# Routed experts of the second feed-forward: gate and up with the weights stationary and 320 tokens moving, without the turns between

## The chip, the cores and the metric

The kernel runs on one core of a Trainium2 chip. The metric is the device time of one execution in microseconds (us), the median of three runs. The core has a tensor engine (PE; its weight loads are listed apart as PEld), a vector engine (DVE), a scalar engine (ACT), GpSimd (POOL) and a sync engine (SP) whose queue issues most DMAs. The engines run their own instruction streams in order and wait on semaphores that the others raise.

## The reference, cut to what matters

The whole program is four layers, each an attention-like part and a feed-forward part, over 4 x 512 = 2048 tokens of 128 features in float32. The change lies in the feed-forward part of the second layer, a mixture of 16 experts of which each token takes two. A token's place in its expert is its rank among the tokens that chose it, and an expert takes at most C = 320 of them:

```python
C = int(np.ceil(CAP_FACTOR * NK / E))      # 1.25 * 4096 / 16 = 320
vals, idx = jax.lax.top_k(probs, K)        # K = 2 of E = 16
expert_inputs = jnp.zeros((E, C, d), x.dtype).at[idx_flat, pos_c].add(x_pair)
# _mlp: jax.nn.silu(h @ wg) * (h @ wu) @ wd, with 176 hidden features
expert_outputs = jax.vmap(_mlp)(expert_inputs, w_gate, w_up, w_down)
gathered = expert_outputs[idx_flat, pos_c] * (vals_flat * within)[:, None]
output_tokens = gathered.reshape(N, K, d).sum(axis=1)
```

So each of 16 experts multiplies up to 320 tokens by a gate and an up matrix of 128 x 176, joins the two, and multiplies the result by a down matrix of 176 x 128.

## The kernel before, in words

Ahead of the stage POOL scatters the rows of all tokens into `expert_in`, a table in device memory with 320 rows for each expert. The stage works on pairs of experts (`NPAIR` = 8), since two experts have 640 rows, which are five tiles of 128 (`PT` = 5); the third tile of a pair is half one expert's and half the other's. Behind the stage the results lie in `expert_out`, and SP gathers them for the next part once every scatter of the two slots has landed (`y_stored`, L567 to L571).

Each tile goes through four steps on PE, all in float32, and each step's result is copied out of PSUM by another engine:

- `turn_in` (L1247): the tile is transposed; ACT's `copy_in` puts it into `xT_in`.
- `gate_and_up` (L692, the helper `mm`): 128 tokens are the stationary operand, the 352 columns of gate and up the moving one; the half tiles are two matmuls on 64 columns of the array each. ACT's `gate` takes the SiLU of the first 176, DVE's `hidden_rows` (L2579) multiplies by the others.
- `turn_hidden` (L1265): the product is transposed again, in two blocks; DVE's `copy_hidden` (L2587) copies both.
- `down` (L692): two matmuls into one result; ACT's `copy_out` writes `y_rows`, and POOL (L661) scatters the 128 rows into `expert_out`.

`run_tiles` sets the order on PE, ACT and DVE: in turn c come step one of tile c, step two of tile c-1, step three of tile c-2 and step four of tile c-3. The first ten turns are written out, the rest is a hardware loop of ten turns (`Fori`). ACT's helper `f` is L1654.

Tokens, gate and up, and down of a pair have two slots each. SP refills a slot for pair q as soon as pair q-2 has left it: tokens (L524) after the copies of its turned tiles, gate and up (L528) after its last product, down (L533) after its last copied result (`y1_ready`). All of a pair's loads raise one semaphore, `x_loaded`, and PE waits for the full count (`PAIR_LOADS`) ahead of the pair's first `turn_in`. DVE waits for the same count in `find_rows` (L2570), which reads the destinations of the rows.

Of the kernel before, what the change touches and what calls it, by code (L numbers as in the profile page):

```python
# [95 lines left out]
def build(nc, a, out):  # L96

    with ExitStack() as ctx:
# [51 lines left out]
        gate_up, down_ = sb("gate_up", [P, 2, 2, 2 * F1]), sb("down", [P, 2, 2, 2, D])  # L150
# [176 lines left out]
        PAIR_LOADS = 16 * 5  # L327
# [38 lines left out]
        SETUP = ("eye_b", "row_numbers", "logits1_0", "chosen1_0", "places1_0", "logits1_1", "chosen1_1", "places1_1", "hid1",  # L366
                 "logits1_2", "chosen1_2", "places1_2", "dt_rep", "a_neg", "conv_diag", "half_b", "wconv", "gap2", "apar", "apar_8")

        def run_tiles(engine, steps):

            per = 2 * PT

            def turn_of(u, begin):
                for c in range(per):
                    for k, step in enumerate(steps):
                        if step is None:
                            continue
                        if c >= k:
                            step(u, c - k, per * u + c - k, begin)
                        elif not begin:  # L380
                            step(u - 1, per + c - k, per * (u - 1) + per + c - k, False)

            turn_of(0, True)
            with engine.Fori(1, E1 // 4) as u:
                turn_of(u, False)
            last = E1 // 4 - 1
            for c in range(len(steps) - 1):
                for k, step in enumerate(steps):
                    if step is not None and k > c:
                        step(last, per + c - k, per * last + per + c - k, False)  # L390
# [5 lines left out]
        def _(sp):  # L396
# [290 lines left out]
        def _(pe):  # L687
# [544 lines left out]
            def tile(c):  # L1232

                p, j = divmod(c, PT)
                if j == PT // 2:
                    return ((slice(0, P // 2), p, 0), (slice(P // 2, P), p, 1))
# [1666 lines left out]
```

## Time and profile before

| | |
|---|---|
| median of three runs | 1132.84 us (1128.87 to 1138.29) |
| span of the profiled execution | 1131.2 us |
| PE busy | 1003.4 us, 89% of the span |
| DVE, ACT, POOL busy | 620.1, 533.9, 199.7 us |
| the stage on PE, first `turn_in` to the end of the last `down` | 613.00 to 680.83 us |

The profiled execution has its span listed and no time of its own around it; the median of the runs lies 1.6 us above that span. Times in the rows are microseconds from the span's start. "Granted clock" is the share of full speed at which PE ran.

### The profile page before, as it was taken

What the parts mean: (1) busy time and instruction counts of PE and PEld (TensorE: products, weight loads), DVE (VectorE), ACT (ScalarE), POOL (GpSimd) and SP (SyncE); (2) the same over time, 40 slices, a digit from 0 to 9 for tenths busy, and PEclk for the clock granted to TensorE, in tenths of its full rate; (3) what the DMA queues carried; (4) which work ended last, traced back from release to release, by engine and by line L of the source; (5) the groups of instructions that cost most, each with busy time, mean ns of one, the idle gap of its engine ahead of it and who ended that gap; (6) DMA issues with size and microseconds to landing.
All of it is one profiled execution on the core that took longest, in us unless ns stands there. A gap on an engine that the chain in (4) does not pass through costs nothing.

```text
span 1131.2 us, 11557 instructions
## 1 busy us (share of the span) xinstructions
PE 1003.4 (89%) x3694; PEld 435.2 (38%) x3694; DVE 620.1 (55%) x1160; ACT 533.9 (47%) x978; POOL 199.7 (18%) x176
## 2 busy tenths in 40 slices
PE   5799999999799999998877996867778999999896
PEld 2345555454222222332233663322224444444343
DVE  2222323332888878767334435379998544645573
ACT  4232223232367667766732442665665424464540
POOL 9100000000000000000274551256663000000000
PEclk9799999999899999999988997989999999999998
DMA  8630000030011211210012436000000211110032
GB/s 168 203 101 1 1 1 1 1 91 0 22 50 43 71 43 42 61 33 1 6 35 52 121 91 190 6 5 1 0 1 1 94 55 47 46 40 19 5 108 75
DMA packets 67020, 54.70 MB, mean 48 GB/s; under 512 B 18584, under 2 KB 58829, under 8 KB 66868
## 3 DMA queue, kind: packets, MB, share of 16 engines
q1 hardware_dynamic: 64660, 51.26, 16.0%
q0 software_dynamic: 2304, 2.76, 0.8%
q8 instruction: 28, 0.46, 0.2%
q14 instruction: 28, 0.23, 0.1%
HBM read 41.65 MB, written 13.77 MB: 49 GB/s over the span
## 4 chain that ended last, share of the span: by engine, by line
PE 71%; DVE 11%; ACT 6%; issue 6%; POOL 2%; DMA 2%; another core or an unknown queue 1%; DVEq 0%; SPq 0%; POOLq 0%; ACTq 0%
PE psum L692 68%; ACT sb_scr L1654 3%; DVE sb_scr L2338 3%; DVE sb_scr L2687 2%; DVE sb_scr L2696 2%; ACT sb_qstack L1654 1%; ACT psum L1654 1%; PE psum L1265 1%; PE psum L849 1%; POOL sb_qstack L626 1%; PE psum L1247 1%; POOL sb_scr L672 0%; DVE sb_scr L2213 0%; DVE sb_x L2189 0%
## 5 line engine op out<-in xcount | busy, mean ns | idle before, releaser
L1654 ACT ACTIVATE sb_scr<-psum 128x512 f32<-128x512 f32 (+3 forms) x640 | 318.6, 536 | 361.6 <-PE psum L692 305.5
L692 PE MATMUL psum<-sb_h,sb_wide 128*128 128x512 f32 x448 | 210.4, 599 | 0.8 <-ACT sb_scr L1654 0.8
L2338 DVE TENSOR_REDUCE sb_scr<-psum 128x2 f32<-128x1024 f32 x128 | 154.9, 1223 | 46.2 <-PE psum L692 45.5
L692 PE MATMUL psum<-sb_scr,sb_wide 128*128 128x512 f32 x256 | 126.3, 594 | 0.8 <-DVE sb_scr L2742 0.8
L692 PEld LDWEIGHTS psum<-sb_h,sb_wide 128*128 128x128 f32 x448 | 83.5, 193 | 93.1 <-issue 91.4
L692 PE MATMUL psum<-sb_kstack,sb_qstack 96*128 96x512 bf16 x256 | 98.4, 395 | 8.3 <-DVE sb_scr L2338 8.1
L2277 DVE TENSOR_SCALAR sb_scr<-psum,sb_b 128x512 f32<-128x512 f32 x48 | 34.6, 748 | 126.1 <-PE psum L692 126.1
L692 PE MATMUL psum<-sb_qstack,sb_kstack 128*128 128x512 bf16 x256 | 99.3, 394 | 3.9 <-ACT sb_scr L1654 2.8
L672 POOL TENSOR_TENSOR sb_scr<-sb_scr 128x512 f32<-128x512 f32 x64 | 83.0, 1302 | 91.7 <-ACT sb_scr L1654 46.0
L1654 ACT ACTIVATE sb_scr<-psum,sb_b 128x512 f32<-128x512 f32 x48 | 31.2, 684 | 137.1 <-PE psum L692 137.1
L643 POOL COPY sb_wide<-sb_wide 128x512 f32<-128x512 f32 x4 | 2.5, 618 | 511.2 <-ACT sb_scr L1654 511.2
L2732 DVE TENSOR_TENSOR sb_scr<-psum,sb_scr 128x512 f32<-128x512 f32 x64 | 44.0, 689 | 81.8 <-ACT sb_scr L1654 81.8
L2687 DVE TENSOR_TENSOR_SCAN sb_scr<-psum,sb_scr 128x512 f32<-128x512 f32 x64 | 77.9, 1218 | 13.9 <-ACT psum L1654 13.9
L692 PE MATMUL psum<-sb_scr,sb_v 128*32 128x512 f32 x512 | 71.3, 629 | 4.8 <-ACT sb_scr L1654 4.8
L692 PEld LDWEIGHTS psum<-sb_scr,sb_wide 128*128 128x128 f32 x256 | 48.0, 190 | 59.0 <-issue 45.6
L692 PE MATMUL psum<-sb_wparts,sb_pick 96*128 96x512 bf16 x128 | 40.7, 400 | 33.7 <-DVE sb_scr L2696 32.8
L692 PE MATMUL psum<-sb_scr,sb_eye 128*128 128x512 f32 x128 | 68.8, 621 | 0.0
L692 PEld LDWEIGHTS psum<-sb_qstack,sb_kstack 128*128 128x128 bf16 x256 | 25.0, 98 | 96.9 <-ACT sb_scr L1654 73.4
L683 POOL CAST sb_scr<-sb_scr 8x512 f32<-8x512 bf16 x4 | 3.1, 777 | 245.0 <-ACT sb_scr L1654 245.0
L661 POOL DMA_INDIRECT expert_out<-sb_scr,sb_row_at x40 | 38.9, 971 | 35.0 <-ACT sb_scr L1654 22.2
L2742 DVE TENSOR_TENSOR sb_scr<-sb_scr 128x512 f32<-128x512 f32 x64 | 43.5, 682 | 2.7 <-PE psum L692 2.6
L1654 ACT ACTIVATE psum<-sb_scr,sb_a_neg 128x512 f32<-128x512 f32 x64 | 43.8, 686 | 1.0 <-DVE sb_scr L2687 1.0
(274 smaller groups left out, 1291.1 us busy)
## 6 DMA issues: line engine op xcount, KB each, us to landing
sb_scr<-weight_rows SPq DMA_DIRECT2D x32, 256.0 KB
sb_qstack<-q_bounce SPq DMA_DIRECT2D x48, 96.0 KB
sb_kstack<-k_bounce SPq DMA_DIRECT2D x144, 32.0 KB
sb_scr<-pick_rows SPq DMA_DIRECT2D x8, 512.0 KB
expert_in<-sb_scr SPq DMA_DIRECT2D x4, 645.0 KB, 6.5
sb_scr<-expert_in SPq DMA_DIRECT2D x8, 322.5 KB
expert_out<-sb_scr SPq DMA_DIRECT2D x4, 512.0 KB, 4.9
sb_scr<-expert_out SPq DMA_DIRECT2D x8, 256.0 KB, 4.9
```

Source lines behind the costliest of these rows:

```text
L626: pool.memset(t, value).then_inc(sem("cleared"), 1)
L661: nc.gpsimd.indirect_dma_start(out=expert_out, out_offset=bass.IndirectOffsetOnAxis(ap=row_at[:, q % 2, j:j + 1], axis=0), in_=y_rows[:, q ...
L672: nc.gpsimd.tensor_tensor(drive[:, n % RB, :], dtx[:, b, :], bcast_b[:, n % RB, :], ALU.mult).then_inc(sem("drive_ready"), 1)
L692: return nc.tensor.matmul(out_, w, r, start=start, stop=stop, **kw)
L849: m = nc.tensor.transpose(psum[:, at, k * P:(k + 1) * P], probs0[:, t % 2, k * P:(k + 1) * P], eye[:])
L1654: return nc.scalar.activation(out_, in_, func, **kw)
L2277: v.tensor_scalar(hidden[:, c % 2, t, :], bank(t), b1[:, t, c:c + 1], 0.0, ALU.add, ALU.max).then_inc(sem("hid_dve"), 1)
L2338: v.reduce_max(headmax[:, g % 2, t:t + 2, j], banks, AX.X).then_inc(sem("maxed"), 1)
L2687: v.tensor_tensor_scan(state[:, i % RB, :], bank(4 + i % RD), drive[:, i % RB, :], 0.0, ALU.mult, ALU.add).then_inc(sem("scanned"), 1)
L2696: v.tensor_tensor(read[:, i % 2, :], bank(2 + i % RC), state[:, i % RB, :], ALU.mult).then_inc(sem("read_ready"), 1)
L2732: v.tensor_tensor(prod2[:, n % PROD2, :], bank(2 * (n % UP2) + 1), gact2[:, n % UP2, :], ALU.mult).then_inc(sem("prod2_ready"), 1)
L2742: v.tensor_tensor(hid2[:, n % HID2, :], spread2[:, at % SPREAD2, :], prod2[:, n % PROD2, :], ALU.mult).then_inc(sem("hid2_ready"), 1)
```

## The change

Gate and up are computed the other way round. An expert is one step (`NSTEP` = 16). PE turns the pair's tiles in (three in the first expert's step, two in the second's), and ACT copies 384 and 256 columns at once. Three matmuls then have weights as stationary operand and all 320 tokens of the expert as the moving one: gate's first 128 features, up's first 128, and one of 112 columns with the remaining 48 of gate and of up (16 cleared columns lie between, so that the up part begins at partition 64). Their results lie with features on the partitions, as `down` needs them, and the second transpose and its copy fall away. `down` goes over an expert's tokens in pieces of 128, 128 and 64, two matmuls each. DVE takes over `copy_out` from ACT. Everything is written out, without the loop. The up weights come in two DMAs (48 columns and 128 columns), six loads to a pair; `hid_high` is cleared by DVE and the 16 columns by POOL.

The conditions for refilling change with it: tokens of pair q now also wait for `rows_known` of pair q-2, and down waits for PE's `y1_done` in place of ACT's `y1_ready`.

```diff
-        gate_up, down_ = sb("gate_up", [P, 2, 2, 2 * F1]), sb("down", [P, 2, 2, 2, D])
+        gate_up, down_ = sb("gate_up", [P, 2, 2, P + HI + F1R + P]), sb("down", [P, 2, 2, 2, D])
...
-        xT_in = view(11616, 2 * P).rearrange("p (r t) -> p r t", r=2)
-        gate_act = view(11872, 2 * F1).rearrange("p (r f) -> p r f", r=2)
-        hid_rows = view(12224, 4 * P).rearrange("p (r f) -> p r f", r=2)
-        hidT = view(0, 4 * P).rearrange("p (r f t) -> p r f t", r=2, f=2)
+        UP_LOW = P + HI + F1R
+        xT_in = view(1792, 2 * PT * P).rearrange("p (r t) -> p r t", r=2)
+        gate_low, gate_high = (view(3072 + 2 * CAP * n, 2 * CAP).rearrange("p (e t) -> p e t", e=2) for n in range(2))
+        hid_low, hid_high = (view(4352 + 2 * CAP * n, 2 * CAP).rearrange("p (e t) -> p e t", e=2) for n in range(2))
...
-        PAIR_LOADS = 16 * 5
+        PAIR_LOADS = 16 * 6
...
+        NSTEP = 2 * NPAIR
+        UP_RING = 4
+
+        def up_bank(s, i):
+
+            return 4 + (3 * s + i) % UP_RING
...
-                for at, n in ((0, "gate"), (F1, "up")):
-                    sp.dma_start(gate_up[:, q % 2, :, at:at + F1],
-                                 a[f"L1_ffn_w_{n}"][2 * q:2 * q + 2].rearrange("e d f -> d e f")).then_inc(x_loaded[q % 2], 16)
+                for at, n, lo, hi in ((0, "gate", 0, F1), (P + HI, "up", P, F1), (UP_LOW, "up", 0, P)):
+                    sp.dma_start(gate_up[:, q % 2, :, at:at + hi - lo],
+                                 a[f"L1_ffn_w_{n}"][2 * q:2 * q + 2, :, lo:hi].rearrange("e d f -> d e f")).then_inc(x_loaded[q % 2], 16)
...
-                    sp.dma_start(down_[0:hi - lo, q % 2, :, k, :],
+                    sp.dma_start(down_[HI * k:HI * k + hi - lo, q % 2, :, k, :],
...
-                    sp.wait_ge(sem("xT1_ready"), PT * (q - 1))
+                    sp.wait_ge(sem("xT1_ready"), 2 * (q - 1))
+                    sp.wait_ge(sem("rows_known"), q - 1)
                     load_tokens(q)
 
-                    sp.wait_ge(sem("hid1_ready"), PT * (q - 1))
+                    sp.wait_ge(sem("hid1_ready"), 4 * (q - 1))
                     load_gate_up(q)
 
                 if q < NPAIR:
-                    sp.wait_ge(sem("y1_ready"), PT * (q - 1))
+                    sp.wait_ge(sem("y1_done"), 2 * (q - 1))
                     load_down(q)
 
...
-                    pool.wait_ge(sem("y1_ready"), PT * q + j + 1)
+                    pool.wait_ge(sem("y1_ready"), 2 * q + (1 if j < 2 else 2))
...
+            def turn_in(s):
+                q, e = divmod(s, 2)
+                if e == 0:
+                    pe.wait_ge(x_loaded[q % 2], PAIR_LOADS * (q // 2 + 1))
+                if s >= 2:
+                    pe.wait_ge(sem("xT1_ready"), s - 1)
+                for i, t in enumerate(((0, 1, 2), (3, 4))[e]):
+                    m = nc.tensor.transpose(psum[:, e, i * P:(i + 1) * P], x_in[:, q % 2, t, 0:D], eye[:])
+                m.then_inc(sem("x1_turned"), 1)
+            def gate_and_up(s):
+                q, e = divmod(s, 2)
+                tokens = xT_in[:, q % 2, e * CAP:(e + 1) * CAP]
+                weights = gate_up[:, q % 2, e, :]
+                pe.wait_ge(sem("xT1_ready"), s + 1)
+                if s >= 2:
+                    pe.wait_ge(sem("hid1_ready"), 2 * (s - 1))
+                mm(bank(up_bank(s, 0), CAP), weights[:, 0:P], tokens).then_inc(sem("up1_done"), 1)
+                if s >= 1:
+                    pe.wait_ge(sem("gate1_ready"), 2 * s - 1)
+                mm(bank(up_bank(s, 1), CAP), weights[:, UP_LOW:UP_LOW + P], tokens).then_inc(sem("up1_done"), 1)
+                if s >= 1:
+                    pe.wait_ge(sem("hid1_ready"), 2 * s - 1)
+                mm(psum[0:UP_LOW - P, up_bank(s, 2), 0:CAP], weights[:, P:UP_LOW], tokens).then_inc(sem("up1_done"), 1)
+            def down(s):
+                q, e = divmod(s, 2)
+                pe.wait_ge(sem("hid1_ready"), 2 * s + 2)
+                if q >= 1:
+                    pe.wait_ge(sem("y1_ready"), 2 * (q - 1) + e + 1)
+                for at, col, row, n in (((0, 0, 0, P), (P, P, 0, P), (2 * P, 2 * P, 0, HI)) if e == 0 else
+                                        ((0, 0, HI, HI), (HI, P, 0, P), (HI + P, 2 * P, 0, P))):
+                    for k, hid in enumerate((hid_low, hid_high)):
+                        m = mm(psum[row:row + n, 2 + e, col:col + D], hid[:, e, at:at + n], down_[:, q % 2, e, k, :],
+                               k == 0, k == 1, tile_position=(0, row))
                 m.then_inc(sem("y1_done"), 1)
             pe.wait_ge(sem("shared_added"), NB)
-            run_tiles(pe, (turn_in, gate_and_up, turn_hidden, down))
+            turn_in(0)
+            for s in range(NSTEP + 1):
+                if s + 1 < NSTEP:
+                    turn_in(s + 1)
+                if s < NSTEP:
+                    gate_and_up(s)
+                if s >= 1:
+                    down(s - 1)
...
+            def copy_in(s):
+                q, e = divmod(s, 2)
+                act.wait_ge(sem("x1_turned"), s + 1)
+                if q >= 2:
+                    act.wait_ge(sem("up1_done"), 6 * (q - 1))
+                at, n = ((0, 3 * P), (3 * P, 2 * P))[e]
+                f(xT_in[:, q % 2, at:at + n], bank(e, n), ACT.Copy).then_inc(sem("xT1_ready"), 1)
+            def gate(s):
+                e = s % 2
+                act.wait_ge(sem("up1_done"), 3 * s + 1)
+                if s >= 2:
+                    act.wait_ge(sem("hid1_ready"), 2 * (s - 1))
+                f(gate_low[:, e, :], bank(up_bank(s, 0), CAP), ACT.Silu).then_inc(sem("gate1_ready"), 1)
+                act.wait_ge(sem("up1_done"), 3 * s + 3)
+                f(gate_high[HI:HI + F1R, e, :], psum[0:F1R, up_bank(s, 2), 0:CAP], ACT.Silu).then_inc(sem("gate1_ready"), 1)
+            copy_in(0)
+            for s in range(NSTEP):
+                if s + 1 < NSTEP:
+                    copy_in(s + 1)
+                gate(s)
...
+            for e in range(2):
+                v.memset(hid_high[:, e, :], 0.0).then_inc(sem("hid_cleared"), 1)
+            def find_rows(q):
+                dve.wait_ge(x_loaded[q % 2], PAIR_LOADS * (q // 2 + 1))
+                if q >= 2:
+                    dve.wait_ge(y_stored[q % 2], 16 * PT * (q // 2))
+                v.tensor_copy(row_at[:, q % 2, :], x_in[:, q % 2, :, D]).then_inc(sem("rows_known"), 1)
+            def expert_hidden(s):
+                e = s % 2
+                if s >= 2:
+                    dve.wait_ge(sem("y1_done"), s - 1)
+                dve.wait_ge(sem("up1_done"), 3 * s + 2)
+                dve.wait_ge(sem("gate1_ready"), 2 * s + 1)
+                v.tensor_tensor(hid_low[:, e, :], bank(up_bank(s, 1), CAP), gate_low[:, e, :], ALU.mult).then_inc(sem("hid1_ready"), 1)
+                dve.wait_ge(sem("up1_done"), 3 * s + 3)
+                dve.wait_ge(sem("gate1_ready"), 2 * s + 2)
+                rr = slice(HI, HI + F1R)
+                if s < 2:
+                    dve.wait_ge(sem("hid_cleared"), s + 1)
+                v.tensor_tensor(hid_high[rr, e, :], psum[rr, up_bank(s, 2), 0:CAP], gate_high[rr, e, :], ALU.mult).then_inc(sem("hid1_ready"), 1)
+            def copy_out(s):
+                q, e = divmod(s, 2)
+                dve.wait_ge(sem("y1_done"), s + 1)
+                if e == 0:
+                    v.tensor_copy(y_rows[0:HI, q % 2, 2, :], psum[0:HI, 2, 2 * P:3 * P])
+                    v.tensor_copy(y_rows[:, q % 2, 0:2, :], bank(2, 2 * P).rearrange("p (t d) -> p t d", t=2)).then_inc(sem("y1_ready"), 1)
+                else:
+                    v.tensor_copy(y_rows[HI:P, q % 2, 2, :], psum[HI:P, 3, 0:P])
+                    v.tensor_copy(y_rows[:, q % 2, 3:5, :],
+                                  psum[:, 3, P:3 * P].rearrange("p (t d) -> p t d", t=2)).then_inc(sem("y1_ready"), 1)
+            for s in range(NSTEP + 1):
+                if s < NSTEP and s % 2 == 0:
+                    find_rows(s // 2)
+                if s < NSTEP:
+                    expert_hidden(s)
+                if s >= 1:
+                    copy_out(s - 1)
```

PE, from the `down` of the last tile of the first pair (tile 4) on, before. L1247 is `turn_in`, L1265 `turn_hidden`, `sb_gate_up` and `sb_down` the weights; `sb_scr` holds tokens and hidden values.

```order
L692 MATMUL psum<-sb_down,sb_scr 128x128 [waits y1_ready,hidT1_ready]
L692 MATMUL psum<-sb_down,sb_scr 128x128
L1247 MATMUL psum<-sb_eye,sb_scr 128x128 [waits xT1_ready]
L692 MATMUL psum<-sb_gate_up,sb_scr 64x352 [waits hid1_ready,xT1_ready]
L692 MATMUL psum<-sb_gate_up,sb_scr 64x352
L1265 MATMUL psum<-sb_eye,sb_scr 128x128 [waits hidT1_ready,hid1_ready]
L1265 MATMUL psum<-sb_eye,sb_scr 128x128
L692 MATMUL psum<-sb_down,sb_scr 128x128 [waits y1_ready,hidT1_ready]
L692 MATMUL psum<-sb_down,sb_scr 128x128
```

The first two rows are tile 4's `down`; a whole turn follows, then a second one of the same kind, and then the `turn_in` that waits for `x_loaded0`, the loads of pair 2.

PE, from the `down` of pair 0's second expert to the turns of pair 2's first, now; L1225 is `turn_in`, L677 `mm`.

```order
L677 MATMUL psum<-sb_down,sb_scr 64x128 [waits hid1_ready]
L677 MATMUL psum<-sb_down,sb_scr 64x128
L677 MATMUL psum<-sb_down,sb_scr 128x128 x4
L1225 MATMUL psum<-sb_eye,sb_scr 128x128 [waits xT1_ready,x_loaded0]
L1225 MATMUL psum<-sb_eye,sb_scr 128x128 x2
L677 MATMUL psum<-sb_scr,sb_gate_up 128x320 [waits hid1_ready,xT1_ready]
L677 MATMUL psum<-sb_scr,sb_gate_up 128x320 [waits gate1_ready]
```

The last `down` of pair 0 (three rows) now stands directly ahead of the `turn_in` that waits for `x_loaded0`.

SP's queue for pairs 2 and 3, before, from the tokens (L524) of pair 2 on.

```order
L524 DMA sb_scr<-expert_in 128x5x129 [waits xT1_ready]
L528 DMA sb_gate_up<-L_ffn_w_gate 128x2x176 [waits hid1_ready]
L528 DMA sb_gate_up<-L_ffn_w_up 128x2x176
L533 DMA sb_down<-L_ffn_w_down 128x2x128 [waits y1_ready]
L533 DMA sb_down<-L_ffn_w_down 48x2x128
L524 DMA sb_scr<-expert_in 128x5x129 [waits xT1_ready]
L528 DMA sb_gate_up<-L_ffn_w_gate 128x2x176 [waits hid1_ready]
```

The same, now.

```order
L508 DMA sb_scr<-expert_in 128x5x129 [waits rows_known,xT1_ready]
L512 DMA sb_gate_up<-L_ffn_w_gate 128x2x176 [waits hid1_ready]
L512 DMA sb_gate_up<-L_ffn_w_up 128x2x48
L512 DMA sb_gate_up<-L_ffn_w_up 128x2x128
L517 DMA sb_down<-L_ffn_w_down 128x2x128 [waits y1_done]
L517 DMA sb_down<-L_ffn_w_down 48x2x128
L508 DMA sb_scr<-expert_in 128x5x129 [waits rows_known,xT1_ready]
L512 DMA sb_gate_up<-L_ffn_w_gate 128x2x176 [waits hid1_ready]
```

The down weights of pair 2 now wait for PE's semaphore `y1_done`, gate and up are three DMAs, and the tokens wait for `rows_known` as well.

## Rows read from the trace of the kernel before

**Rows 1.** The page: busy time, share of the span, instructions.
```profile
PE 1003.4 (89%) x3694; PEld 435.2 (38%) x3694; DVE 620.1 (55%) x1160; ACT 533.9 (47%) x978; POOL 199.7 (18%) x176
```

**Rows 2.** Chain that ended last, 600 to 692 us: start, length, work.
```profile
609.68 3.19 DMA sb_scr<-expert_in
613.00 0.32 PE psum L1247
...
682.57 2.08 DMA expert_out<-sb_scr,sb_row_at
...
685.12 3.37 DMA sb_scr<-expert_out
```

**Rows 3.** Busy time by stretch: length, busy us by engine, granted clock, DMA share, GB/s.
```profile
612.00:680.00 68.00, 63.14 (x405) 42.86 (x404) 28.88 (x90) 29.64 (x118) 35.94 (x37) 1.00 0.38 102
```

**Rows 4.** Instruction groups, 612 to 690 us; the last two are of 380 to 600 us.
```profile
L661 POOL DMA_INDIRECT expert_out<-sb_scr,sb_row_at x40 | 38.9, 971 | 35.0 <-ACT sb_scr L1654 22.2 <-issue 12.8
L1654 ACT ACTIVATE sb_scr<-psum 128x128 f32<-128x128 f32 x80 | 19.4, 279 | 31.4 <-PE psum L692 19.8 <-PE psum L1247 6.9 <-issue 2.6
L2587 DVE COPY sb_scr<-psum 128x256 f32<-128x256 f32 x40 | 16.6, 416 | 0.8 <-PE psum L1265 0.7
...
L1654 ACT ACTIVATE sb_scr<-psum 128x512 f32<-128x512 f32 x216 | 116.8, 593 | 71.7 <-PE psum L692 55.8 <-DVE sb_scr L2546 10.5 <-DVE sb_scr L2351 4.5
...
L2546 DVE TENSOR_TENSOR sb_scr<-psum,sb_scr 128x512 f32<-128x512 f32 x3 | 2.1, 688 | 0.0
```

**Rows 5.** PE's instructions in order, 619.5 to 628.3 us: start, length, what.
```profile
619.64 0.66 PE L692 MATMUL psum<-sb_down,sb_scr 128*64 128x128 f32 x8
620.23 0.33 PE L1247 MATMUL psum<-sb_eye,sb_scr 128*128 128x128 f32 x1
...
621.21 0.61 PE L692 MATMUL psum<-sb_down,sb_scr 128*128 128x128 f32 x4
621.66 0.27 PE L1247 MATMUL psum<-sb_eye,sb_scr 128*128 128x128 f32 x1
621.77 0.76 PE L692 MATMUL psum<-sb_gate_up,sb_scr 128*128 128x352 f32 x2
622.36 0.38 PE L1265 MATMUL psum<-sb_eye,sb_scr 128*128 128x128 f32 x2
622.58 0.61 PE L692 MATMUL psum<-sb_down,sb_scr 128*128 128x128 f32 x4
...
623.23 0.81 PE L692 MATMUL psum<-sb_gate_up,sb_scr 128*64 128x352 f32 x4
623.97 0.44 PE L1265 MATMUL psum<-sb_eye,sb_scr 128*128 128x128 f32 x2
```

**Rows 6.** All engines in order around a reload of down weights, 652 to 664 us.
```profile
658.16 1.00 ACT L1654 ACTIVATE sb_scr<-psum 128x128 f32<-128x128 f32 x5 [1.80 <-PE psum L692]
...
658.46 0.88 SPq L533 DMA_DIRECT2D sb_down<-L_ffn_w_down  x2
...
661.01 0.32 PE L1247 MATMUL psum<-sb_eye,sb_scr 128*128 128x128 f32 x1 [0.72 <-DMA sb_down<-L_ffn_w_down]
```

**Rows 7.** Who waited, 612 to 690 us: us in total, times, longest.
```profile
PE psum L1247 <- DMA sb_down<-L_ffn_w_down: 1.4, 2, 0.7
```

**Rows 8.** PE alone by stretch: length, busy, granted clock, DMA share, GB/s.
```profile
418.20:420.10 1.90, 0.00 (x0) 1.00 0.00 0
421.60:424.80 3.20, 3.20 (x12) 0.50 0.01 4
...
582.00:588.60 6.60, 6.27 (x13) 0.50 0.07 22
...
754.30:756.50 2.20, 0.00 (x0) 1.00 0.01 4
756.70:759.70 3.00, 2.75 (x8) 1.00 0.00 0
```

**Rows 9.** All engines in order, the stage's end, 672 to 692 us.
```profile
679.49 1.34 PE L692 MATMUL psum<-sb_down,sb_scr 128*128 128x128 f32 x8
...
682.57 0.97 POOL L661 DMA_INDIRECT expert_out<-sb_scr,sb_row_at  x1 [0.30 <-issue]
...
684.71 5.53 SPq L571 DMA_DIRECT2D sb_scr<-expert_out  x8
```

More of the change, by code:

```diff
@@ L365, in build @@
         setup = sem("setup")
-        SETUP = ("eye_b", "row_numbers", "logits1_0", "chosen1_0", "places1_0", "logits1_1", "chosen1_1", "places1_1", "hid1",
+        SETUP = ("eye_b", "row_numbers", "logits1_0", "chosen1_0", "places1_0", "logits1_1", "chosen1_1", "places1_1",
                  "logits1_2", "chosen1_2", "places1_2", "dt_rep", "a_neg", "conv_diag", "half_b", "wconv", "gap2", "apar", "apar_8")
[L369 to L390, printed above, removed]
+        NSTEP = 2 * NPAIR
+        UP_RING = 4
+        def up_bank(s, i):
+            return 4 + (3 * s + i) % UP_RING
         block = ctx.enter_context(nc.Block())
@@ L617, in _ @@
             clears = [(wraw, 0.0), (b2[:], 0.0), (node_b[:], 0.0), (eps[:], EPS), (one[:], 1.0), (woT[:], 0.0),
[L618 removed]
+                      (blank, 0.0), (shared_down[:], 0.0), (down_[:], 0.0), (gate_up[:, :, :, F1:P + HI], 0.0), (v32[:], 0.0), (qstack[64:P, :, :], 0.0), (kstack[64:96, :, :], 0.0),
                       (kstack[96:P, :, :], 1.0), (wparts[:], 0.0), (ones_b[:], 1.0), (bias3[:], 0.0), (router1_row[:], 0.0),
@@ L1229, in score_tokens @@
                 m.then_inc(sem("route_scored"), 1)
[L1232 to L1236, printed above, removed]
-                return ((slice(0, P), p, j // (PT // 2 + 1)),)
-            def turn_in(u, c, n, begin):
-                r = c // PT
-                if c % PT == 0:
-                    pe.wait_ge(x_loaded[r], PAIR_LOADS * (u + 1))
-                if c >= 2 or not begin:
-                    pe.wait_ge(sem("xT1_ready"), n - 1)
-                nc.tensor.transpose(psum[:, c % 2, 0:P], x_in[:, r, c % PT, 0:D], eye[:]).then_inc(sem("x1_turned"), 1)
@@ L1249, in gate_and_up @@
-            def gate_and_up(u, c, n, begin):
-                pe.wait_ge(sem("xT1_ready"), n + 1)
-                if c >= 2 or not begin:
-                    pe.wait_ge(sem("hid1_ready"), n - 1)
-                for rows_, p, e in tile(c):
-                    m = mm(psum[rows_, 2 + c % 2, 0:2 * F1], xT_in[:, c % 2, rows_], gate_up[:, p, e, :],
-                           tile_position=(0, rows_.start))
-                m.then_inc(sem("up1_done"), 1)
-            def turn_hidden(u, c, n, begin):
-                pe.wait_ge(sem("hid1_ready"), n + 1)
-                if c >= 2 or not begin:
-                    pe.wait_ge(sem("hidT1_ready"), n - 1)
-                for k in range(2):
-                    m = nc.tensor.transpose(psum[:, 4 + c % 2, k * P:(k + 1) * P], hid_rows[:, c % 2, k * P:(k + 1) * P], eye[:])
-                m.then_inc(sem("hid1_turned"), 1)
@@ L1268, in down @@
-            def down(u, c, n, begin):
-                pe.wait_ge(sem("hidT1_ready"), n + 1)
-                if c >= 2 or not begin:
-                    pe.wait_ge(sem("y1_ready"), n - 1)
-                for rows_, p, e in tile(c):
-                    for k in range(2):
-                        m = mm(psum[rows_, 6 + c % 2, 0:D], hidT[:, c % 2, k, rows_], down_[:, p, e, k, :], k == 0, k == 1,
-                               tile_position=(0, rows_.start))
+            def turn_in(s):
[7 more added lines that the diff above has]
+                m.then_inc(sem("x1_turned"), 1)
@@ L2884, in _ @@
             add_batch3(NB - 1)
-N_CLEARED = 20
+N_CLEARED = 21
 N_FFN1 = 4 + 2 + 4 + 2
```

39 lines of the change are left out of this document (removed).

## The prediction, made before the run

> **What bounds the kernel now.** I read the page first: PE is busy for 89% of the span [rows 1], so the question for any stage is whether PE's stream moves. Then the chain that ended last: the stage starts when the first tokens have landed, the first turn runs at 613.00 us, and it ends when POOL's last scatter, issued at 682.57, has landed 2.08 us later and SP can gather [rows 2]. In between PE is busy for 63.1 of 68.0 us at a granted clock of 1.00, which is the 2.4 GHz level, while DVE and ACT are busy for 29 and 30 [rows 3]. So PE sets the pace of this stage, from 613.00 to 680.83 (679.49 + 1.34) [rows 9], 67.8 us for 40 tiles. POOL is close behind: a scatter takes 0.97 us and the gap after it is 0.30 at least [rows 4, 9], and 40 of them need 51 us. The DMA waits cost PE next to nothing: two of 0.7 us [rows 7].
>
> **PE's work, before and after.** Rows 5 give the price of each step as the distance from one start to the next: a turn 0.11 us (621.66 to 621.77), gate and up of a tile 0.59 (621.77 to 622.36), two turns 0.22, and the four passes of a full tile's down 0.45 (621.21 to 621.66). The after kernel has:
> - turns: 40 as before, 40 x 0.11 = 4.4 us; the 80 of the hidden values are gone (8.8 us less);
> - gate and up: 0.59 us are 352 columns, so 320 take 0.54. Three for each of 16 experts: 48 x 0.54 = 25.8 us. Before it was 40 x 0.59 = 23.5, plus what half tiles cost. The matmul of 112 weight columns streams the same 320 tokens and is not cheaper. So turning the product round costs 2 us, it doesn't save them;
> - down: three pieces an expert, 48 x 0.45 = 21.6 us (40 before, with the two halves of a half tile side by side);
> - changes between the 128- and the 64-column form. A half tile's down takes 0.59 instead of 0.45, the turn behind it 0.17 instead of 0.11; its gate and up 0.74 (623.23 to 623.97) instead of 0.59 [rows 5]. That is 0.2 to 0.3 us for a block that goes in and out. The after kernel has one 64-column block in each expert's down: 16 x 0.3 = 4.8 us, as many blocks as before (two in a pair).
> To this 0.9 us come for the start (turns and the first copy, which nothing hides) and the last drain. Sum: 4.4 + 25.8 + 21.6 + 4.8 + 0.9 = 57.5 us, against 67.8: **10.3 us less**, if nothing waits. Between 8 and 13, since the mode change can cost 0.15 or 0.4 us.
>
> The Trainium skill ("TensorEngine Tiling (Array Packing)", Key Properties) says that going from one tiling mode to another drains the engine, while different tiles work in parallel. By that rule the half tiles before shared their time and the lone 64-column piece after wastes half the array; the trace agrees, eight passes in 0.59 us where four full ones take 0.45 [rows 5]. Had I counted the pieces of 64 at half price, as two side by side, the sum would be 16 x 0.22 = 3.6 us lower.
>
> **The other engines have room.** ACT copies 128 columns in 0.28 us and 512 in 0.59 [rows 4]; its two gates of 320 and one copy of 256 or 384 are at most 3 x 0.59 = 1.8 us in a step of 3.5. DVE has two products (at most 0.69 each, the row of 512 columns), copies of 0.42 and 0.28: at most 2.1 us. POOL's 51 us fit as well. The removal of loop turns and of a cleared tile, and the tiny extra clearing on POOL, I put at nothing: they lie beside other work, and 0.2 us would be their price.
>
> **The reload of a pair, which moves onto PE's path.** This is the step that decides. A pair's first turn waits for all of its loads, down weights too, and these can't be issued before the slot's last down is done. Before, two whole turns (2 x 1.37 us) stood between that down and the waiting turn, and the wait was mostly hidden [rows 7]. After, PE's order is turn_in(s+1), gate_and_up(s), down(s-1): down(2q-3) is the last user of the slot of pair q, and the very next instruction is turn_in(2q), which waits for that slot. Nothing stands between. So for the six pairs 2 to 7 the whole way from "slot free" to "weights landed" is PE idle time, and everything behind the turn on PE (gate_and_up(2q-1), down(2q-2)) waits with it, though it needs none of those loads.
>
> Its length is in the trace: ACT's copy ends at about 658.45, SP issues the two loads at 658.46 (0.88 us), and the turn runs at 661.01 [rows 6]: 2.55 us. To this come 0.16 us for the drain of the last pass (a pass of 0.11 us ends 0.27 us after its start) and 0.3 for starting again (a first turn of 0.33 and a gate and up of 0.85 where 0.27 and 0.76 are usual). **3.0 us each, 18.0 us in all.** Bounds: 2.2 if SP's second DMA lands early, 3.5 if the loads of gate and up, now three DMAs issued some 3.6 us ahead of the down loads, are still on their way. The tokens follow the down loads in both kernels. SP stands in that wait with only the next tokens behind it, so no other queue suffers. POOL's scatters and find_rows have 3 us to spare in a period of 10.
>
> The Trainium skill ("DMA: Bandwidth & Descriptors", Anatomy of one DMA) gives about 2.0 us of fixed time for a DMA plus its bytes. The trace's 2.55 us from the trigger to the turn, with two issues in it, agrees. By that page alone the stall would be 2.0 + 0.3 (128 KB) + 0.4 for the first issue, about the same 18 us.
>
> **The tail.** Before, SP gathers 3.9 us after PE's end (684.71 - 680.83). After, the last expert's three tiles are released together: copies of 0.28 + 0.42 on DVE, some 0.5 for POOL to start, two scatters at 1.28, and 2.1 for the last to land, 5.9 us: **2.0 us more** (1 to 3).
>
> **The clock.** Before the stage ran at 1.00 throughout [rows 3]; its waits for DMAs were 0.7 us at most [rows 7]. Elsewhere PE stood still for longer. I looked at every idle stretch of PE of 1.9 to 3.5 us that began at full clock behind the first 100 us: there are eight, and after seven the granted clock went to 0.50, the 1.2 GHz level, for 3.2 us or more with PE fully busy, as at 418.20; only the one at 754.30 had no such stretch behind it [rows 8]. The new stalls of 2.6 us are of that kind. 3.2 us at half clock do 1.6 us of work less. With five of six stalls followed by it and 1.5 us each: **7.5 us**. Bounds: 0 if the stalls are too short, and some 20 if every stall brings 6.6 us of half clock, as the one from 582.0 on lasted [rows 8].
>
> **Sum.** 1131.2 - 10.3 + 18.0 + 2.0 + 7.5 = 1148.4 us of span; with the 1.6 us by which the median lies above the span, **1150 us**, 1.5% slower. A measurement of this kernel can tell about 1% from no change.
>
> **The rivals.**
> - The same stalls, but the clock holds. For it: the work on both sides of a stall is dense, and one gap of 2.3 us passed. Against: seven of eight. Time: 1150 - 7.5 = 1142.5 us, +0.9%. 0.2.
> - The stall isn't exposed, and the kernel ends faster. The place is the wait of the pair's first turn for `x_loaded`; it decides at a stall of (10.3 - 2.0) / 6 = 1.4 us: below that the change pays. For it: the trace before shows only 0.7 us of wait there, and a load may land in 1.4 us when the queues are empty, as they are more often now. Against: both waits in the trace that show the whole way took about 2.5 us, and two issues alone take 0.88. With no stall at all it gives 1132.8 - 8.3 = 1124.5 us; POOL's 51 us from about 620 on bound it there too. 0.12.
> - Half clock for longer: each stall is followed by 6 us or more of it, or the six come close enough that the clock hardly recovers. 6 x 3.3 = 20 us instead of 7.5: 1162 us. For it: the stretch of 6.6 us [rows 8]. Against: between stalls lie 7 us of dense work. 0.13.
> - My forecast, 1144 to 1156 us: 0.55.
>
> **How the numbers follow.** Slower by over 1% (above 1144.2): the forecast and the long half clock, 0.55 + 0.13 = 0.68. Within 1%: the clock holding, 0.2. Faster: 0.12. The range goes from the low end of the second case (1142.5 less 4 for cheaper mode changes and shorter stalls, so 1138) to just short of the third (1160).
>
> **What would show it.** PE's waits: six for the down weights at the first turn of a pair, about 2.5 us each. If their sum is under 8 us, the central step fell. The stage on PE should last 57.5 us and the stalls, 83 in all with the half clock. Gate and up should read 0.54 us from start to start, and no second transpose. The granted clock should show about five stretches of 0.5, each right behind a stall. If PE's work without waits is not near 57 us, the sum of the steps was wrong. Behind the stage nothing should change but the phase of the clock.

## The result and the profile after

The changed kernel takes 1147.64 us (median of four runs, 1146.31 to 1155.79), the kernel before 1133.82 in four runs beside it (1128.87 to 1138.29). The ratio is 1.0142, with a 95% interval of 1.0087 to 1.0198: slower, by 1.4%. The profiled execution took 1148.94 us, with a span of 1147.1 and a mean granted clock of 0.951.

The page of the profile has as much PE work as [rows 1], on a longer span. DVE is as busy as before: it took over ACT's copies of the results and gave up those of the second turn. ACT has 10 us less.

```profile
PE 1003.3 (87%) x3614; PEld 438.9 (38%) x3614; DVE 619.6 (54%) x1145; ACT 524.3 (46%) x906; POOL 199.2 (17%) x177
```

By stretch (columns as in [rows 3]): in the stage PE is now idle for 17 of 82 us, where it was for 5 of 68.

```profile
612.00:694.00 82.00, 65.14 (x328) 47.59 (x328) 27.79 (x73) 22.26 (x50) 34.00 (x35) 0.90 0.31 83
```

Who waited, 612 to 712 us, against the 1.4 us of [rows 7]:

```profile
PE psum L1225 <- DMA sb_down<-L_ffn_w_down: 15.1, 6, 2.6
```

The chain of waits, in answer to [rows 2]. The stage starts at 612.78, six times the chain goes through the load of down weights instead of PE, and behind the last matmul stand five scatters.

```profile
612.78 0.88 PE psum L1225 x3
...
621.95 3.30 PE psum L677 x18
625.69 2.04 DMA sb_down<-L_ffn_w_down
627.77 0.55 PE psum L1225 x3
628.32 4.76 PE psum L677 x18
...
648.42 2.05 DMA sb_down<-L_ffn_w_down
650.52 0.55 PE psum L1225 x3
651.07 3.09 PE psum L677 x18
...
685.41 7.77 PE psum L677 x48
...
699.19 2.07 DMA expert_out<-sb_scr,sb_row_at
701.73 3.43 DMA sb_scr<-expert_out
```

The price of each step, from start to start, in PE's rows behind the third stall, which stand in full clock. Against [rows 5] the second transpose is gone; three multiplications by 320 tokens (gate, up and the one with 112 columns), six passes in the rows, take 1.62 us, that is 0.54 each.

```profile
650.52 0.55 PE L1225 MATMUL psum<-sb_eye,sb_scr 128*128 128x128 f32 x3 [2.54 <-DMA sb_down<-L_ffn_w_down]
650.90 1.78 PE L677 MATMUL psum<-sb_scr,sb_gate_up 128*128 128x320 f32 x6
652.52 1.64 PE L677 MATMUL psum<-sb_down,sb_scr 128*128 128x128 f32 x12
654.09 0.44 PE L1225 MATMUL psum<-sb_eye,sb_scr 128*128 128x128 f32 x2
```

PE alone by stretch: two stalls with what followed, then the stage's start (columns: length, busy, granted clock, DMA share, GB/s). The first stall is followed by half clock, the third is not, though it is as long. Ahead of the stage PE is idle for 10 us, and the stage starts cold.

```profile
625.30:627.70 2.40, 0.00 (x0) 1.00 0.33 83
628.80:632.00 3.20, 3.20 (x11) 0.50 0.13 37
...
648.00:650.50 2.50, 0.00 (x0) 1.00 0.41 90
650.60:653.80 3.20, 3.20 (x20) 1.00 0.44 138
...
602.70:612.70 10.00, 0.00 (x0) 0.60 0.29 78
612.80:618.30 5.50, 5.35 (x15) 0.50 0.25 66
```

The stage's end, in answer to [rows 9]:

```profile
690.15 3.02 PE L677 MATMUL psum<-sb_down,sb_scr 128*128 128x128 f32 x24
...
692.79 0.97 POOL L646 DMA_INDIRECT expert_out<-sb_scr,sb_row_at  x1 [0.30 <-DVE sb_scr L2579]
...
694.07 0.97 POOL L646 DMA_INDIRECT expert_out<-sb_scr,sb_row_at  x1 [0.31 <-DVE sb_scr L2582]
...
699.19 0.97 POOL L646 DMA_INDIRECT expert_out<-sb_scr,sb_row_at  x1 [0.30 <-issue]
...
701.33 0.92 SPq L556 DMA_DIRECT2D sb_scr<-expert_out  x2
```

### The profile page after: what moved, and what is told of

It reads as the page before. It is cut to its first block, busy times and chain, and to the rows that moved or that the text cites. A ratio compares the mean times of both kernels' runs of the same rounds, so it can differ in the third digit from the quotient of the medians.

```text
span 1147.1 us, 11010 instructions
## 1 busy us (share of the span) xinstructions
PE 1003.3 (87%) x3614; PEld 438.9 (38%) x3614; DVE 619.6 (54%) x1145; ACT 524.3 (46%) x906; POOL 199.2 (17%) x177
## 4 chain that ended last, share of the span: by engine, by line
PE 69%; DVE 11%; issue 7%; ACT 6%; POOL 4%; DMA 3%; SPq 1%; DVEq 0%; POOLq 0%; ACTq 0%
PE psum L677 67%; DVE sb_scr L2324 3%; ACT sb_scr L1639 3%; POOL expert_in L635 2%; DVE sb_scr L2689 2%; DVE sb_scr L2698 1%; ACT psum L1639 1%; DMA sb_down<-L_ffn_w_down 1%; POOL sb_scr L657 1%; ACT sb_qstack L1639 1%; PE psum L1225 1%; PE psum L834 1%; DVE sb_scr L2199 0%; DMA sb_scr<-pick_rows 0%; DVE sb_x L2175 0%
## 5 line engine op out<-in xcount | busy, mean ns | idle before, releaser
L1639 ACT ACTIVATE sb_scr<-psum 128x512 f32<-128x512 f32 (+3 forms) x568 | 309.2, 579 | 387.5 <-PE psum L677 300.1
L677 PE MATMUL psum<-sb_h,sb_wide 128*128 128x512 f32 x448 | 211.8, 602 | 0.8 <-ACT sb_scr L1639 0.8
L677 PE MATMUL psum<-sb_scr,sb_wide 128*128 128x512 f32 x256 | 126.3, 594 | 0.8 <-DVE sb_scr L2744 0.8
L677 PEld LDWEIGHTS psum<-sb_h,sb_wide 128*128 128x128 f32 x448 | 83.9, 194 | 93.8 <-issue 92.1
L677 PE MATMUL psum<-sb_kstack,sb_qstack 96*128 96x512 bf16 x256 | 98.9, 398 | 8.3 <-DVE sb_scr L2324 8.2
L677 PE MATMUL psum<-sb_qstack,sb_kstack 128*128 128x512 bf16 x256 | 99.5, 395 | 3.9 <-ACT sb_scr L1639 2.8
L677 PE MATMUL psum<-sb_scr,sb_v 128*32 128x512 f32 x512 | 71.1, 628 | 4.8 <-ACT sb_scr L1639 4.8
L677 PEld LDWEIGHTS psum<-sb_scr,sb_wide 128*128 128x128 f32 x256 | 48.0, 190 | 58.9 <-issue 45.6
L677 PE MATMUL psum<-sb_scr,sb_eye 128*128 128x512 f32 x128 | 69.6, 627 | 0.0
L677 PE MATMUL psum<-sb_wparts,sb_pick 96*128 96x512 bf16 x128 | 41.3, 405 | 31.8 <-DVE sb_scr L2698 30.9
L677 PEld LDWEIGHTS psum<-sb_qstack,sb_kstack 128*128 128x128 bf16 x256 | 25.0, 98 | 97.0 <-ACT sb_scr L1639 73.7
```

The lines of the kernel that those rows point to most:

```text
L677: return nc.tensor.matmul(out_, w, r, start=start, stop=stop, **kw)
L1639: return nc.scalar.activation(out_, in_, func, **kw)
```

## The experiments

All kernels side by side. "Stage" is PE's, from the first turn to the end of the last down; "to gather" is from the first turn to SP's first gather, which is what the rest of the program waits for; the difference is to the second profile of the kernel before. Ratios are to the runs of the kernel before on the same chip, while the profiles come from several chips; times with no ratio are of one run. "The last three together" has all loads apart, the warm start, the paired halves and the row numbers later. The two kernels with full pieces leave out the right rows of each pair's third tile.

| kernel | stage, us | to gather, us | difference | ratio (95%) or time |
|---|---|---|---|---|
| before, first profile | 67.8 | 71.7 | +2.9 | 1 |
| before, again | 64.6 | 68.8 | 0 | 1133.46 us |
| changed | 80.4 | 88.6 | +19.8 | 1.0142 (1.0087 to 1.0198) |
| changed, again | 80.4 | 88.7 | +19.9 | 1.0197 (1.0145 to 1.0249) |
| down's loads apart | 61.8 | 70.9 | +2.1 | 1.0047 (1.0016 to 1.0079) |
| all loads apart | 62.2 | 71.3 | +2.5 | 1.0042 (1.0008 to 1.0075) |
| turns later | 68.0 | 76.7 | +7.9 | 1.0084 (1.0045 to 1.0124) |
| stalls filled | 75.8 | 83.9 | +15.1 | 1.0136 (1.0095 to 1.0177) |
| full pieces | 61.6 | 70.8 | +2.0 | 1126.93 us |
| warm start | 60.4 | 69.5 | +0.7 | 1.0017 (0.9977 to 1.0058) |
| halves paired, warm start | 59.1 | 68.1 | -0.7 | 1.0020 (0.9986 to 1.0055) |
| row numbers later | 59.6 | 67.8 | -1.0 | 0.9996 (0.9956 to 1.0037) |
| the last three together | 52.6 | 61.7 | -7.1 | 0.9928 (0.9894 to 0.9961) |
| full pieces, rows later | 55.1 | 63.5 | -5.3 | 1129.68 us |

### Is it the wait of the turn for the down weights?

One semaphore more, so that only `down` waits for the down weights; then a third one for up and gate, so that the turn waits for the tokens alone.

```diff
-  sp.dma_start(down_[...], ...).then_inc(x_loaded[q % 2], 16)
+  sp.dma_start(down_[...], ...).then_inc(down_loaded[q % 2], 16)
...
   def down(s):
+      if e == 0:
+          pe.wait_ge(down_loaded[q % 2], DOWN_LOADS * (q // 2 + 1))
```

> The changed kernel with one edit: the down weights of a pair raise a semaphore of their own, and only the pair's first down waits for it; the first turn waits for tokens, gate and up alone. Theory (the stall is the down reload standing directly ahead of the turn that waits for it, six times 2.5 us, and the clock falls behind it): the six waits for down weights are gone; up to 1 us each may stay for gate and up, issued some 3.5 us ahead. PE's stage falls from 80.4 us to 61 to 65, and the time to 1128 us (1125 to 1133), under the 1133.8 of the kernel before. Rival (the turned-round product or the other engines are the cost, the wait is only where the slack shows): the time stays above 1143 us and PE waits for ACT, DVE or POOL instead.

> As before, and gate and up have a semaphore of their own too, so that a pair's first turn waits for its tokens alone. Theory: no DMA wait of more than 0.3 us is left on PE inside the stage; PE's stage is 57.5 us plus some 2.5 for half clock at its start, 60 us; the end of the stage is then set by POOL's scatters (40 at 1.28 us), and the time is 1126 us (1123 to 1130). If it is not below the run with only the down weights apart, gate and up were never late. Rival as there: above 1143.

The six gaps are gone in both, and the half clock within the stage with them: 80.4 us become 61.8 and 62.2. The ratio falls from 1.014 or 1.020 to 1.0047 and 1.0042. The first keeps one wait of 0.3 us of a turn for the up weights; taking it away as well gains nothing. So the stall and what follows from it are the whole slowdown but for some 0.4%, and the place is the wait ahead of the turn. Both expectations had the time fall below that of the kernel before, and there they missed: with the stalls gone the change still isn't a gain, though PE's stage is 2.4 us shorter than before. That is taken up below.

### The same wait, with work ahead of it

The weights still come late and the turn still waits for all six loads, but `gate_and_up(s)` is written ahead of `turn_in(s + 1)`.

```diff
-                if s + 1 < NSTEP:
-                    turn_in(s + 1)
                 if s < NSTEP:
                     gate_and_up(s)
+                if s + 1 < NSTEP:
+                    turn_in(s + 1)
```

> The changed kernel with all waits as they are, only PE's order in a step is another: gate_and_up(s), turn_in(s+1), down(s-1) in place of turn_in(s+1) first. So 1.6 us of gate and up stand between the last down of a slot and the turn that waits for its reload. Theory: each of the six waits shrinks from 2.5 to 0.9 us, the clock no longer falls behind them (three half-clock stretches of the changed kernel's trace inside the stage are gone), 6 x 1.6 + 3 x 1.5 = 14 us less, 1133.5 us (1130 to 1138). Rival (the length of the stage comes from the work): 1147.

```profile
PE psum L1225 <- DMA sb_down<-L_ffn_w_down: 6.2, 6, 1.2
```

1.62 us of gate and up ahead of the wait take 1.5 us from each of the six (15.1 to 6.2), and none of the shorter gaps (0.90 to 1.19 us) is followed by half clock. The stage is 12.4 us shorter, where 14 less in the kernel's time was expected. The load is as late as it was; what stands between the slot's last reader and the wait decides.

### What the clock takes

Eleven multiplications of the identity matrix by itself, results unused, stand ahead of each of the six waits, so that PE works while it waits.

```diff
+                if e == 0:
+                    if q >= 2:
+                        for _ in range(11):
+                            mm(psum[:, 0, 3 * P:4 * P], eye[:], eye[:])
+                    pe.wait_ge(x_loaded[q % 2], PAIR_LOADS * (q // 2 + 1))
```

> The changed kernel with its six stalls left as they are, but in each of them PE does 11 extra float32 matmuls of 128 x 128 on the unit matrix into a free part of a PSUM bank (2.35 us at full clock), ahead of the wait for the loads. It separates the wait from the clock. Theory: the six gaps shrink to some 0.3 us in the trace while the turns start no earlier; the granted clock stays at 1.00 from 618 us to the end of the stage; the three half-clock stretches cost 1.5 us each, so the time falls by 4.5 us to 1143 us (1140 to 1146). If the half clock costs nothing: 1147.6. If it was the whole loss (the waits alone being harmless): under 1138.

PE alone by stretch, in the kernel with the stalls filled:

```profile
618.00:686.00 68.00, 67.72 (x439) 1.00 0.34 91
```

The clock holds, and the stage is 75.8 us instead of 80.4. Those 4.6 us are the price of the half clock inside the stage, which the profile of the changed kernel gives too: its three slow steps behind a stall take 5.30, 5.18 and 5.04 us where dense ones take 3.64, 4.6 us more in all. The times of whole kernels, 1.0136 beside 1.0142 and 1.0197, can't tell so little, so this rests on the stage alone.

### Do the two kernels repeat?

> The changed kernel once more, unaltered, so that it stands in the same series as the variants: 1.4% over the kernel before (1.0 to 1.9%). Its six waits for down weights should again be 2.4 to 2.6 us each; how many of them are followed by half clock will differ (it was three of six), which is where its spread comes from.

> The kernel before, unaltered, for a second profile: the first came from an execution some 5 us over the usual time. It shows whether the stage's 67.8 us on PE and 71.7 us to the gather are typical, and whether PE starts the stage at full clock (as in the first profile, where the shared expert's part ran late) or at half clock (as the changed kernel did). If the first profile is typical, both repeat within 1 us; if it was a slow one, the stage is 2 to 5 us shorter.

The changed kernel repeats: 80.4 us again, with stalls of 2.49 to 2.61 us, and its ratio lies just over the expected range. Again three of the six are followed by half clock, and they are the same three, the first, second and fifth, where the expectation had their number differ. The kernel before does not repeat. In the second profile its stage starts at half clock, as in every other kernel here, and is still 3.2 us shorter than in the first, which was warm. PE alone by stretch at its start, then all engines over the stage:

```profile
610.20:615.80 5.60, 5.45 (x15) 0.50 0.03 8
...
610.00:676.00 66.00, 64.47 (x408) 44.57 (x408) 28.28 (x89) 32.73 (x121) 37.42 (x39) 0.96 0.36 102
```

PE is idle for 1.5 of 66 us there and was for 4.9 of 68 in [rows 3]. ACT's standstills of over 1 us, as the 1.80 us in [rows 6], come nine times in the stage of the first profile behind its start and twice in the second; the 1.4 us of [rows 7] are not in it at all. At full clock the second stage would be 64.6 - 2.7 = 61.9 us, not the 67.8 of the first. Its turns say the same: six pairs go by between those at 623.99 and 670.14 us, 7.69 us a pair, 61.5 for eight. Why one execution has these waits and the other hasn't stays open, with one profile of each.

### What holds the stage once the stall is gone

In the kernel with all loads apart PE ends at 674.87 and SP gathers at 683.99, 9.1 us later. Who waited there:

```profile
DVE sb_row_at L2563 <- DMA expert_out<-sb_scr,sb_row_at: 22.8, 6, 3.9
...
POOL expert_out L648 <- DVE sb_scr L2588: 10.9, 7, 2.6
```

DVE stands in `find_rows` of pair q until POOL's scatters of pair q-2 have landed, with the products and copies of the running expert behind it, and POOL then waits for those copies. The two engines hold each other up. One edit to the kernel with all loads apart moves `find_rows` behind them:

```diff
-                if s < NSTEP and s % 2 == 0:
-                    find_rows(s // 2)
                 if s < NSTEP:
                     expert_hidden(s)
                 if s >= 1:
                     copy_out(s - 1)
+                if s < NSTEP and s % 2 == 0:
+                    find_rows(s // 2)
```

> The variant with all three semaphores apart, and DVE's find_rows, which waits until POOL's scatters of the pair before the last have landed, comes behind the step's products and copies instead of ahead of them. In that variant DVE stood in this wait for 22.8 us in six waits and POOL waited 10.9 us for copies that were queued behind it. Theory (with the stall gone, this wait and POOL's one queue set the end): POOL's waits for DVE fall under 4 us, the gather starts 5 to 8 us earlier after the first turn than the variant's 71.3 us, and the time is 5 to 8 us lower, under the kernel before. Rival (POOL's scatters are the bound by their number alone, the waits only fill up): POOL's last scatter is issued no more than 2 us earlier.

DVE's waits for the scatters are gone, POOL's for DVE fall to 7.7 us, and the gather comes 67.8 us behind the first turn instead of 71.3. That is 3.5 us, where 5 to 8 were expected. PE now works without a wait behind its first step and takes 7.07 us a pair (623.01 to 630.08), and POOL, whose five scatters of a pair need 6.4, waits for it. The ratio, 0.9996, is that of no change.

### The half pieces

Each expert's `down` has one piece of 64 tokens that stands alone. One kernel gives these pieces the form of 128 (the third tile of a pair then holds results of other tokens):

```diff
-  ((0, 0, 0, P), (P, P, 0, P), (2 * P, 2 * P, 0, HI)) if e == 0 else
-  ((0, 0, HI, HI), (HI, P, 0, P), (HI + P, 2 * P, 0, P))
+  ((0, 0, 0, P), (P, P, 0, P), (HI + P, 2 * P, 0, P)) if e == 0 else
+  ((0, 0, 0, P), (HI, P, 0, P), (HI + P, 2 * P, 0, P))
```

> A look at the price of the 64-column form. The variant with all semaphores apart, but each expert's short piece of down is done with 128 columns of the array too, over tokens that another piece covers already; so the third tile of each pair holds the wrong tokens' rows, and nothing else is left out. If entering and leaving the 64-column form costs 0.3 us each time, PE's stage falls from 62.2 us to 57.4 us; if it costs nothing, it stays.

> The price of the 64-column form once more, now where no wait can hide it. In the earlier look PE waited 4.6 us for products that stood behind find_rows, and its stage shortened by 0.6 us only. Here all three semaphores are apart, find_rows is behind the products, and each expert's short piece of down uses 128 columns over tokens that another piece covers (the third tile of each pair holds the wrong tokens' rows; nothing else is left out). If a block in the 64-column form costs 0.3 us, PE's stage falls from 59.6 us to 54.8 us; if 0.15 us, to 57.2; if nothing, it stays.

With all loads apart it moved the stage by 0.6 us only, and PE waited instead:

```profile
PE psum L679 <- DVE sb_scr L2572: 4.6, 6, 1.1
```

With the row numbers later as well, the same edit took the stage from 59.6 to 55.1 us: 4.4 us for 16 blocks, 0.28 each. With the row numbers ahead, DVE had hidden this price. The Trainium skill ("TensorEngine Tiling (Array Packing)", Key Properties) has a change of tiling mode drain the engine; the 0.28 us agree with it, though no run here shows the draining itself.

### A warm start, and the halves side by side

Two edits on top of all loads apart. Seven multiplications of the identity ahead of the stage's first turn keep PE working while the first tokens load; and the two half pieces of a pair are done in one block, on the two halves of the array (with two copies of a pair on DVE for four).

```diff
+            pe.wait_ge(sem("scattered"), 16 * K1 * NT)
+            for _ in range(7):
+                mm(psum[:, 0, 3 * P:4 * P], eye[:], eye[:])
             turn_in(0)
```

```diff
+                pieces = (((0, 0, 0, 0, P), (0, P, P, 0, P)) if e == 0 else
+                          ((0, 2 * P, 0, 0, HI), (1, 0, 0, HI, HI), (1, HI, P, 0, P), (1, HI + P, 2 * P, 0, P)))
```

> The variant with all three semaphores apart, plus seven extra matmuls on the unit matrix while PE waits for the first tokens (from the landing of the last scatter on), into a bank that nobody uses then. In the changed kernel and in the variant PE had stood still for 10 us there and began the stage with 5.7 us at half clock. Theory (that start costs 2 to 2.8 us): half clock ends 2 to 3.4 us earlier after the first turn, PE's stage falls from 62.2 to 60 to 60.5 us, the time by 2 us against the variant. Rival (the start is hidden by POOL's backlog at the end): PE's stage is shorter but the gather starts no earlier.

> As e6, and the two pieces of 64 tokens of a pair are done one beside the other on the two halves of the array's columns, in the second expert's step, with one copy for the whole tile. It takes away one 64-column block and one piece of down in each pair: 0.45 + 0.3 - 0.14 = 0.6 us a pair, 4.9 us in all. PE's stage 55 to 56 us, less than POOL's scatters need (50 us from the first at 621 on, and the last lands 2.1 later), so the gather starts some 63 to 66 us after the first turn instead of 71.3, and the time is 5 to 8 us under the variant with all semaphores apart and at or under the kernel before. Rival (PE no longer sets the end of the stage, POOL does): PE's stage is shorter by 5 us but the gather comes under 2 us earlier than in e6.

> All edits at once: semaphores apart, the warm start, the halves of 64 side by side, find_rows behind the products. PE's stage 55 to 57 us, the gather 61 to 64 us after the first turn (68.1 with find_rows ahead), POOL scattering almost without a break (40 at 1.28 us from 8 us after the first turn on, landing 2.1 later, is the floor: 60 us). Time 1% under the kernel before (0.5 to 1.3%). Rival (what lies behind the stage takes the gain back, as with the other variants, whose gather came as early as before's or earlier and whose time was still 0.2 to 0.4% over it): within 0.3% of the kernel before.

The warm start takes 1.8 us from the stage and as much from the way to the gather: the first 1.9 us of the stage still run at half clock, where 5.5 or more did. The paired halves take 1.3 more, where 4 to 5 were expected, and bring the gather 1.4 us nearer, as the rival expectation had it. PE waited instead for products that stood on DVE behind the row numbers:

```profile
PE psum L679 <- DVE sb_scr L2576: 4.8, 6, 1.1
```

Together with the row numbers later, which frees them, the stage is 52.6 us, under the 55 to 57 expected, and the ratio 0.9928 (0.9894 to 0.9961): the only kernel here whose interval lies below that of the one before, by 0.7% where 1% was expected. What bounds it is POOL. Its scatters in order, from the first tile to the last:

```profile
616.05 0.99 POOL L648 DMA_INDIRECT expert_out<-sb_scr,sb_row_at  x1 [11.80 <-DVE sb_scr L2588]
...
640.97 0.97 POOL L648 DMA_INDIRECT expert_out<-sb_scr,sb_row_at  x1 [0.31 <-DVE sb_scr L2588]
642.24 0.97 POOL L648 DMA_INDIRECT expert_out<-sb_scr,sb_row_at  x1 [0.30 <-issue]
...
667.78 0.97 POOL L648 DMA_INDIRECT expert_out<-sb_scr,sb_row_at  x1 [0.30 <-issue]
```

After one early gap of 2.2 us it never stops: 1.28 us from start to start, 51.7 us between the first and the last. PE ends at 660.81 us, 7 us ahead of the last scatter's start.

## Why the prediction was right, and where it wasn't

The forecast was 1150 us, the measured median is 1147.64, and the mechanism it rested on is shown: the wait moved directly behind the slot's last reader, and taking it off the turn takes the slowdown away but for some 0.4%. Measured against the second profile of before, the +19.8 us to the gather are made of: PE's work -5.2, six stalls +16.4, half clock behind them +4.6, tail +4.0. The prediction had -10.3, +18.0, +7.5 and +2.0. Each of its sizes was off (by 5.1, 1.6, 2.9 and 2.0 us) and the errors cancelled in large part: that 1150 lies so near is partly luck. The 19.8 us lie between the 16 and 22 us that the two ratios of whole kernels make.

- **PE's new work.** Predicted 57.5 us. The kernel with the rows later has a stage of 59.6 us, of which the cold start takes some 2.7 to 2.9 (5.5 us at half clock do 2.7 less), so 56.7 to 56.9. Its prices held: 0.54 us for 320 columns, 0.28 for a half piece where 0.3 was taken.
- **PE's work before.** The gain of 10.3 us was the step that failed most. It subtracted a sum of bare steps from a stage of 67.8 us as it stood, waits included. Rows 5 alone would have given 40 x 1.37 = 54.8 us for full tiles, and the half tiles' extra on top, which the 7.69 us of a pair in the second profile put at 7.69 - 5 x 1.37 = 0.84 a pair, 6.7 in all. The rest to 67.8 was waiting and thin overlap of one execution. The second profile puts the work at 61.9 us, so that the gain is 5.2.
- **The stall.** Predicted six of 3.0 us. PE's idle time in them is 2.43 to 2.56 us each, 15.1 in all; with the drain and the restart, what is left of the stage for each is (80.4 - 56.7 - 2.7 - 4.6) / 6 = 2.7 us, a remainder and not a reading. The way is the one of [rows 6]: SP issues at 625.27, 0.42 us pass, the load takes 2.04. The Trainium skill ("DMA: Bandwidth & Descriptors", Anatomy of one DMA) puts the fixed time of a DMA issued from GpSimd at about 2.0 us, and its bytes on top. SP's loads of 128 KB here land after 1.94 to 2.07 us, bytes included, so 2.0 us is near for the whole, and an estimate by that page, 2.3 us, comes out some 0.3 too long.
- **The clock.** The size of one, 1.5 us, was right (1.66, 1.54 and 1.40), the count was not: three of six, not five, in both profiles. Eight idle stretches elsewhere in the program were no sound base for the share, and PE was not fully busy behind all of the seven, as the prediction has it: behind the one from 680.9 on it was busy for 1.64 of 6.20 us. What tells the three that are followed by half clock from the three that aren't, when all are within 0.13 us of each other in length in one profile, no run here settles; that they are the same three in both speaks against pure chance. That the stage starts cold was not in the sum. It does so in the changed kernel and in the second profile of before alike, so it makes no difference between those two; in the first, PE had stood still for 0.90 us only and started warm.
- **The tail.** Predicted +2.0, with three tiles behind PE's end; measured 701.33 - 693.17 = 8.16 us where the second profile of before has 4.16. The last two downs run back to back (24 passes from 690.15), POOL is busy with the pair before until 693.8, and all five scatters of the last pair come after it, from 694.07 to 699.19. The order of the last steps was there to be read in the code: the last turn of the loop has no turn-in and no gate and up between the two downs.
- **The other engines' room.** "POOL's scatters and find_rows have 3 us to spare" held only as long as PE stalled. This does not touch the forecast but the rival that ended faster: without a stall it had 1124.5 us, 0.7% faster. The kernels with the loads apart have no stall and are 0.4 to 0.5% slower. Its break-even stall of 1.4 us rested on the gain of 10.3 and the tail of 2.0; with 5.2 and 4.0 it is (5.2 - 4.0) / 6 = 0.2 us. DVE's and POOL's waits for each other take even that: 1.0042 with them, 0.9996 without, though the two intervals overlap.
- **The other rivals.** "The clock holds" would have been 1142.5 us. The kernel with the stalls filled is this case: its stage loses 4.6 us instead of 7.5, and 1.0136 doesn't stand apart from 1.0142. Half clock for 6 us or more behind each stall is refuted: each of the three stretches behind a stall is about 3.4 us long, and the other stalls have none.

## What to carry to other kernels

When a step order is shortened, look for each wait on a refilled slot and count the work between the slot's last reader and that wait: here 2.7 us of it had all but hidden a reload of 2.5 us, and with none left six stalls outweighed all that the change removed. A semaphore of its own for each group of loads, waited for where it is read, takes them away. Take a stage's old cost from the same sum of steps as the new one, not from its length in one profile, and once a wait is gone ask which engine the next kernel would wait for: here PE's gain showed only when DVE no longer waited for POOL in front of what POOL waited for, and reached the kernel's time only together with the warm start and the paired halves.

## What the runs showed of the hardware

- Stalls of the same length on PE (2.43 to 2.61 us, between steps of dense work) were followed by half clock three times in six, at the same three places in both profiles of the changed kernel; six gaps of 0.90 to 1.19 us, in one profile, were not followed by it.
- After 10 us without PE work the first 5.5 us of the stage ran at 0.50; with seven small matmuls ahead of it the first 1.9 us did, and the stage was 1.8 us shorter.
- Twenty-eight runs of the kernel before on one chip lie within 1.5% of each other (1121.62 to 1137.95 us), so that 4 us in a stage are seen in its profile and hardly in the whole kernel's time.
